# Two pairs of heads per burst of scores and of value products, norms' roots on ScalarE with a Newton step, key scaling on GpSimd, and new orders of the work

**Trace summary.** One profiled execution on the slowest core, in us unless ns is written; L12 is line 12 of the kernel. 1 busy time (PEld: TensorE's weight loads), 2 busy tenths in 40 slices (PEclk: granted clock), 3 DMA queues, 4 the chain that ended last, 5 costly groups with the idle time before them and its releaser, 6 DMA issues. The chain is left out here.

```text
span 3406.9 us, 94080 instructions
## 1 busy us (share of the span) xinstructions
PE 3192.7 (94%) x29920; PEld 2730.4 (80%) x29920; DVE 2806.2 (82%) x8983; ACT 2514.0 (74%) x6928; POOL 2255.4 (66%) x2027
## 2 busy tenths in 40 slices
PE   6996699999999999999999999999999999769978
PEld 5774588888888888888888888888888888757768
DVE  6995588888888888888888888888888888569944
ACT  6884577877778777877778777787777778469932
POOL 5764655689765897667976679855788656266520
PEclk8998899999999999999999999999999999879989
DMA  2100000011000110000100001100010000020000
GB/s 69 51 29 26 19 9 9 4 35 41 20 9 4 32 41 23 5 8 29 40 26 5 8 23 41 32 5 8 22 42 28 8 8 1 3 76 17 11 5 22
DMA packets 37194, 75.99 MB, mean 22 GB/s; under 512 B 6096, under 2 KB 14496, under 8 KB 36800
## 3 DMA queue, kind: packets, MB, share of 16 engines
q0 software_dynamic: 12048, 40.65, 4.2%
q1 hardware_dynamic: 25008, 33.72, 2.9%
HBM read 54.45 MB, written 4.19 MB: 17 GB/s over the span
## 5 line engine op out<-in xcount | busy, mean ns | idle before, releaser
L683 ACT ACTIVATE probs<-probs,nbias,qsc 128x128 f32<-128x128 f32 x1536 | 740.5, 485 | 139.1 <-DVE nbias L468 138.5
L849 POOL TENSOR_TENSOR qk_tok<-qk_tok,rot_tmp 128x512 f32<-128x512 f32 x384 | 493.3, 1285 | 380.3 <-DVE rot_tmp L515 379.8
L842 POOL TENSOR_TENSOR probs<-probs,rinv 128x512 f32<-128x512 f32 x384 | 425.4, 1108 | 215.7 <-DVE rinv L452 215.7
L263 PE MATMUL ps_mm<-wh,xth 128*128 128x512 f32 x1152 | 484.9, 421 | 29.8 <-DVE rot_tmp L515 25.2
L265 PE MATMUL ps_mm<-wh,xtl 128*128 128x512 f32 x1152 | 455.9, 396 | 0.0
L264 PE MATMUL ps_mm<-wl,xth 128*128 128x512 f32 x1152 | 455.2, 395 | 0.0
L462 DVE CUSTOM_DVE_ANT_0 probs<-ps_sim,mask 128x128 f32<-128x128 f32 x1536 | 351.4, 283 | 43.8 <-issue 21.4
L703 ACT ACTIVATE squares<-ps_mm 128x512 f32<-128x512 f32 x384 | 230.3, 600 | 145.5 <-PE ps_mm L265 107.3
L515 DVE TENSOR_TENSOR rot_tmp<-ps_mm,rope 128x256 f32<-128x256 f32 x768 | 286.1, 414 | 41.5 <-POOL qk_tok L849 41.1
L263 PE MATMUL ps_mm<-xnh,wh 128*124 128x256 f32 (+1 forms) x1056 | 305.8, 290 | 6.0 <-DVE xnl L563 2.6
L509 DVE TENSOR_TENSOR qk_tok<-ps_mm,rope 128x512 f32<-128x512 f32 x384 | 262.3, 683 | 51.9 <-ACT squares L703 43.7
(11 more groups left out here) (265 smaller groups left out, 10189.0 us busy)
## 6 DMA issues: line engine op xcount, KB each, us to landing
raw<-in_stack_w POOLq DMA_DIRECT2D x98, 256.0 KB, 3.0
ycur<-y SPq DMA_DIRECT2D x48, 256.0 KB, 2.3
raw<-in_stack_w POOLq DMA_DIRECT2D x22, 248.0 KB, 2.9
a_raw<-in_stack_w POOLq DMA_DIRECT2D x16, 256.0 KB, 3.0
shifted<-y SPq DMA_DIRECT2D x48, 56.0 KB, 1.9
c_raw_int<-in_ffn_w POOLq DMA_DIRECT2D x9, 256.0 KB, 3.1
y<-in_x SPq DMA_DIRECT2D x8, 256.0 KB, 2.8
a_c_in_tile<-in_ctx SPq DMA_DIRECT2D x8, 256.0 KB, 3.0
```

The source lines that it names most:

```text
L263: pe.matmul(out, lhs_h, rhs_h, start=start, stop=False, **kw)
L683: mm = sc.activation(probs[:, r % 2, c, :], probs[:, r % 2, c, :], ACT.Exp, bias=nbias[:, r, c:c + 1], scale=qsc[:, p, c:c + 1], accum_out ...
L842: gp.tensor_tensor(probs[:, r % 2], probs[:, r % 2], rinv[:, r, :].unsqueeze(2).broadcast_to([P, BLOCKS, P]), ALU.mult).then_inc(normed, 1)
L849: gp.tensor_tensor(qk_tok[:, which, t, :], qk_tok[:, which, t, :], rot_tmp[:], ALU.add).then_inc(qk_rotated, 1)
```

**Old kernel.**

| quantity | value |
|---|---|
| median of 3 runs | 3408.89 us (3408.72 to 3412.06) |
| the profiled execution, its own time | 3408.59 us |
| span of its trace | 3406.9 us |
| mean granted TensorE clock | 0.978 of full speed |
| TensorE matmuls busy | 3192.7 us (94%) |
| VectorE busy | 2806.2 us (82%) |
| ScalarE busy | 2514.0 us (74%) |
| GpSimd busy | 2255.4 us (66%) |

**Computes.**

```python
def l2norm(t):
    return t / jnp.maximum(jnp.linalg.norm(t, axis=-1, keepdims=True), 1e-12)
...
def attn_layer(x, Wqkv, qs, ksc, Wo):        # 16 heads of 64
    q, k, v = jnp.split(x @ Wqkv, 3, -1)     # each split into heads
    q = l2norm(q) * qs
    k = l2norm(k) * ksc
    q = q * cos * scale + rotate_half(q) * sin * scale
    k = k * cos * inv + rotate_half(k) * sin * inv
    out = local_attention(q, k, v)           # windows of 64 tokens, each sees itself and the one before
    return out @ Wo
...
def ffn_layer(x, g, bln, W1, b1, W2, b2):
    mu = x.mean(-1, keepdims=True)
    var = ((x - mu) ** 2).mean(-1, keepdims=True)
    xn = (x - mu) / jnp.sqrt(var + 1e-05) * g + bln
    hg = xn @ W1 + b1
    a, gate = jnp.split(hg, 2, -1)
    return a * jax.nn.gelu(gate, approximate=False) @ W2 + b2
```

**Patch.** Scores and value products are issued for two pairs of heads at once: the calls for even pairs return at once, and those for odd pairs do both, into both halves of their PSUM banks. `probsT` has a second buffer for that. The inverse norms are computed as exp(-0.5 ln s) on ScalarE, after a clamp on VectorE, and refined by a Newton step of three operations on VectorE. The key scaling and the bias b2 move from VectorE to GpSimd. The two half-width products of the rotation become one. The buffer for arriving weights has one half in place of two, and a unit is loaded after the one before it is split. ScalarE's table of functions is loaded explicitly after the gelu. All four orders of jobs are new; the diff shows TensorE's, and leaves out those of the other engines and some lines that only pass arguments on. In the last feed-forward phase the row statistics of a sample are taken one step earlier and its normalisation comes first in the step.

```diff
 PE_SLOTS = [
-    [("qk", 4, 1)],
-    [("up", 0, 3), ("tr", 2, 1), ("weigh values", 0, 5), ("scores", 0, 2), ("tr", 3, 1), ("turn probs", 0, 4),
-     ("qk", 5, 1), ("up", 1, 3), ("tr", 4, 1), ("scores", 0, 1), ("weigh values", 0, 4)],
+    [("scores", 0, 6), ("scores", 0, 5), ("weigh values", 0, 8), ("turn probs", 0, 8), ("qk", 1, 1),
+     ("scores", 0, 4), ("wo", 2, 3), ("qk", 2, 1), ("turn probs", 0, 7), ("tr", 7, 2), ("qk", 3, 1),
+     ("turn probs", 0, 6), ("scores", 0, 3), ("weigh values", 0, 7), ("wo", 3, 3), ("tr", 0, 1), ("scores", 0, 2),
+     ("turn probs", 0, 5), ("qk", 4, 1), ("tr", 1, 1), ("weigh values", 0, 6), ("scores", 0, 1),
+     ("weigh values", 0, 5), ("turn probs", 0, 4), ("tr", 2, 1), ("qk", 5, 1), ("wo", 0, 2), ("turn probs", 0, 3),
+     ("tr", 3, 1), ("qk", 6, 1), ("weigh values", 0, 4), ("v", 0, 1), ("xnt", 0, 3), ("weigh values", 0, 3),
+     ("tr", 4, 1), ("turn probs", 0, 2), ("qk", 7, 1), ("v", 1, 1), ("scores", 0, 0), ("gate", 0, 3),
+     ("weigh values", 0, 2)],
     [],
-    [("turn probs", 0, 5), ("qk", 6, 1), ("up", 2, 3), ("qk", 7, 1)],
-    [("weigh values", 0, 6), ("scores", 0, 3), ("turn probs", 0, 5), ("v", 0, 1), ("w2", 0, 3),
-     ("weigh values", 0, 5), ("scores", 0, 2), ("turn probs", 0, 4), ("wo", 2, 2), ("w2_last", 0, 3), ("v", 1, 1),
-     ("wo", 3, 2), ("tr", 5, 1), ("v", 2, 1), ("v", 3, 1), ("xt", 0, 0), ("turn probs", 0, 3),
-     ("weigh values", 0, 4), ("scores", 0, 1), ("tr", 6, 1), ("tr", 7, 1), ("qk", 0, 0), ("weigh values", 0, 3),
-     ("scores", 0, 0)],
-    [("xnt", 0, 2)],
-    [("qk", 1, 0), ("turn probs", 0, 4), ("wo", 0, 1), ("qk", 2, 0), ("weigh values", 0, 4), ("scores", 0, 1),
-     ("tr", 0, 0), ("turn probs", 0, 3), ("qk", 3, 0), ("weigh values", 0, 3), ("gate", 0, 2), ("gate", 1, 2),
-     ("turn probs", 0, 2), ("gate", 2, 2), ("tr", 1, 0), ("scores", 0, 0)],
-    [("wo", 1, 1)],
+    [],
+    [("gate", 1, 3), ("gate", 2, 3), ("tr", 5, 1), ("scores", 0, 2), ("wo", 1, 2), ("up", 0, 3)],
+    [("up", 1, 3)],
+    [("turn probs", 0, 6), ("up", 2, 3), ("v", 2, 1)],
+    [],
+    [("xt", 0, 0), ("weigh values", 0, 8), ("v", 3, 1), ("w2", 0, 3), ("qk", 0, 0), ("w2_last", 0, 3), ("tr", 6, 1)],
 ]
...
-    raw = sb("raw", [P, 2, 512])
+    raw = sb("raw", [P, 512])
...
+    root = sb("root", [P, 2, 16])
+    step_ = sb("step_", [P, 2, 16])
     minus_half = sb("minus_half", [P, 32])
     qsc = sb("qsc", [P, PAIRS, 4])
     qkT = sb("qkT", [P, 2, PAIRS, SEQ])
     v = sb("v", [P, TILES, INNER])
     v_mixed = sb("v_mixed", [P, INNER])
     probs = sb("probs", [P, 2, BLOCKS, P])
-    probsT = sb("probsT", [P, BLOCKS, P])
+    probsT = sb("probsT", [P, 2, BLOCKS, P])
...
         def weigh_values(g, p, m):
 
+            if p % 2 == 0:
+                return
             pe.wait_ge(pt_moved, g + 1)
-            if later(g):
-                pe.wait_ge(otl_ready, g)
+            if later(g, 1):
+                pe.wait_ge(otl_ready, g - 1)
             pe.wait_ge(v_moved, 4 * m + (2 if p < 4 else 4))
             pe.wait_ge(v_mixed_ready, 4 * m + (2 if p < 4 else 4))
-            cols = [slice((2 * p + h) * DH, (2 * p + h + 1) * DH) for h in range(2)]
-            o = [ps_o[h * DH:(h + 1) * DH, 0:SEQ] for h in range(2)]
-            for h in range(2):
-                pe.matmul(o[h][:, 0:P], v[:, 0, cols[h]], probsT[:, h, :], start=True, stop=True)
-            for h in range(2):
-                pe.matmul(o[h][:, P:P + HALF], v_mixed[:, cols[h]], probsT[:, 2 + h, 0:HALF], start=True, stop=True)
-            for h in range(2):
-                pe.matmul(o[h][:, P + HALF:SEQ], v[:, 1, cols[h]], probsT[:, 2 + h, HALF:P], start=True,
-                          stop=True).then_inc(pv_done, 1)
+            for q in range(2):
+                turned = probsT[:, q]
+                cols = [slice((2 * (p - 1 + q) + h) * DH, (2 * (p - 1 + q) + h + 1) * DH) for h in range(2)]
+                o = [ps_o[h * DH:(h + 1) * DH, q * SEQ:(q + 1) * SEQ] for h in range(2)]
+                for h in range(2):
+                    pe.matmul(o[h][:, 0:P], v[:, 0, cols[h]], turned[:, h, :], start=True, stop=True)
+                for h in range(2):
+                    pe.matmul(o[h][:, P:P + HALF], v_mixed[:, cols[h]], turned[:, 2 + h, 0:HALF], start=True, stop=True)
+                for h in range(2):
+                    pe.matmul(o[h][:, P + HALF:SEQ], v[:, 1, cols[h]], turned[:, 2 + h, HALF:P], start=True,
+                              stop=True).then_inc(pv_done, 1)
...
         def scores(g, p, m):
 
 
+            if p % 2 == 0:
+                return
             pe.wait_ge(tr_moved, 8 * m + (4 if p < 4 else 8))
-            if later(g):
-                pe.wait_ge(sim_masked, g)
+            if later(g, 1):
+                pe.wait_ge(sim_masked, g - 1)
             settle(pe)
-            for t in range(TILES):
-                for h in range(2):
-                    rows = slice(h * DH, (h + 1) * DH)
-                    keys = qkT[rows, 1, p, :].rearrange("d (b q) -> d b q", q=HALF)
-                    for e in range(2):
-                        mm = pe.matmul(ps_sim[h][e * HALF:(e + 1) * HALF, t * P:(t + 1) * P],
-                                       qkT[rows, 0, p, t * P + e * HALF:t * P + (e + 1) * HALF],
-                                       keys[:, t:t + 2, :] if e == 0 else keys[:, t:t + 3:2, :], start=True, stop=True)
-                        if t == TILES - 1:
-                            mm.then_inc(sim_done, 1)
+            for q in range(2):
+                for t in range(TILES):
+                    for h in range(2):
+                        rows = slice(h * DH, (h + 1) * DH)
+                        keys = qkT[rows, 1, p - 1 + q, :].rearrange("d (b q) -> d b q", q=HALF)
+                        for e in range(2):
+                            mm = pe.matmul(ps_sim[h][e * HALF:(e + 1) * HALF, q * SEQ + t * P:q * SEQ + (t + 1) * P],
+                                           qkT[rows, 0, p - 1 + q, t * P + e * HALF:t * P + (e + 1) * HALF],
+                                           keys[:, t:t + 2, :] if e == 0 else keys[:, t:t + 3:2, :], start=True, stop=True)
+                            if t == TILES - 1:
+                                mm.then_inc(sim_done, 1)
...
         def mask_and_max(g, p, r, m):
-            dve.wait_ge(sim_done, 4 * g + 4)
+            dve.wait_ge(sim_done, 4 * g + (8 if p % 2 == 0 else 4))
...
         def low_outputs(g, r):
-            dve.wait_ge(oth_ready, g + 1)
-            ve.tensor_tensor(by_tile(otl[:, r, :]), by_parity(ps_o[:, 0:SEQ]), by_tile(oth[:, r, :].bitcast(F32)),
+            dve.wait_ge(oth_ready, g + (2 if r % 2 == 0 else 1))
+            half = ps_o[:, r % 2 * SEQ:(r % 2 + 1) * SEQ]
+            ve.tensor_tensor(by_tile(otl[:, r, :]), by_parity(half), by_tile(oth[:, r, :].bitcast(F32)),
                              ALU.subtract).then_inc(otl_ready, 1)
 
...
-                for s in range(2):
-                    mm = ve.tensor_tensor(tmp4[:, :, s, :], ps4[:, :, 1 - s, :],
-                                          rope[:, which, 1, t, 32 * s:32 * s + 32].unsqueeze(1).broadcast_to([P, 8, 32]),
-                                          ALU.mult)
-                mm.then_inc(rot_part, 1)
+                ve.tensor_tensor(tmp4, ps4[:, :, ::-1, :],
+                                 rope[:, which, 1, t, :].rearrange("p (s d) -> p s d", s=2).unsqueeze(1)
+                                 .broadcast_to([P, 8, 2, 32]), ALU.mult).then_inc(rot_part, 1)
                 if t == 0 and which == 0 and (idx >= 4 or later(m)):
-                    dve.wait_ge(rn_part, 2 * m + (1 if idx >= 4 else 0))
+                    dve.wait_ge(ssc_ready, 2 * m + (1 if idx >= 4 else 0))
                 ve.tensor_reduce(ss[:, which, :].rearrange("p (a b c) -> p a b c", a=4, b=2)[:, :, t, :],
...
-        def norm_keys(m, c):
-
-            dve.wait_ge(rnk_ready, 2 * m + c + 1)
-            dve.wait_ge(qk_rotated, 8 * m + 4 * c + 4)
-            for t in range(TILES):
-                kt = qk_tok[:, 1, t, :].rearrange("p (a c d) -> p a c d", a=4, c=2)
-                ve.tensor_tensor(kt, kt, rn[:, 1, :].rearrange("p (a b c) -> p a b c", a=4, b=2)[:, :, t, :]
-                                 .unsqueeze(3).broadcast_to([P, 4, 2, DH]), ALU.mult).then_inc(kn_ready, 1)
+        def clamp_norms(m, c):
+
+            i = 2 * m + c
+            dve.wait_ge(squares_summed, 8 * m + 4 * c + 4)
+            if later(i):
+                dve.wait_ge(rn_ready, i)
+            settle(dve)
+            ve.tensor_scalar(ssc[:], ss[:], 1e-24, 3.0e38, ALU.max, ALU.min).then_inc(ssc_ready, 1)
+
+        def refine_norms(m, c):
+
+            i = 2 * m + c
+            dve.wait_ge(root_ready, i + 1)
+            ve.tensor_tensor(step_[:], root[:], ssc[:], ALU.mult).then_inc(rn_part, 1)
+            dve.wait_ge(rn_part, 2 * i + 1)
+            ve.scalar_tensor_tensor(out=step_[:], in0=step_[:], scalar=-0.5, in1=root[:], op0=ALU.mult,
```

(209 more changed lines are left out.)

4 lines of the change are left out of this document (2 added, 2 removed).

**Effect.** The kernel needs nearly the same time, 0.17% less.

The changed kernel takes 3403.3 us (median of 11 runs, 3398.9 to 3410.3) where the kernel before takes 3410.1 us. The ratio is 0.9983, with a 95% interval of 0.9975 to 0.9991: the medians differ by 6.8 us, a gain of 0.2%, where 50 us were forecast.

The account below looks back on a forecast made before the run. The prediction took TensorE to set the pace in the six middle layers, busy 990 of 1,000 us. Its sum was 3408.9 - 53 (switches) - 9 (last stage) + 12 (new waits) = 3359 us, between 3328 and 3396 us.

Parts of the forecast that it names:

- fewer switches of TensorE: Middle layers: burst boundaries per sample step fall from 25 to 14, at 0.10 us each over 48 steps, 53 us less.
- the last feed-forward: Last stage: normalised rows computed earlier take away most of TensorE's 15.7 us of waiting for them, 9 us less.
- new waits: Middle steps: a burst starts only when both its pairs are ready, eight such chains a step, 12 us more.
- the work that moves between the other engines: Middle layers: powers, key scaling and rotation products taken from VectorE, ScalarE and GpSimd are mostly off the path, only slack.
- The slower outcome: Middle steps: lumpy ScalarE and VectorE work costs TensorE 0.35 us at eight bursts, 134 us; about 3480 us; slower 0.08.

**Why the prediction was wrong.**

**What was forecast:** 3359 us, between 3328 and 3396 us, from four terms: 53 us less by fewer switches of TensorE, 9 us less in the last feed-forward, 12 us more for new waits, and nothing for the work that moves between the other engines. Measured: 3403.3 us, 6.8 us below the kernel before (ratio 0.9983, 0.9975 to 0.9991).

**The main cause, and the step that failed.** The change also takes away one half of the buffer into which the next layer's weights arrive, and moves each load behind the split before it. The prediction gave this edit no term and didn't mention it: it read GpSimd's 721 busy us in 1,000 as slack, and with it all that the change does to GpSimd's list as off the path. With the two halves put back, and all else of the change kept, the kernel took 3363.4 us in place of 3403.3 us: that edit had eaten 40 us of gain. GpSimd's list is in order, and the normalisation of the probabilities, for which TensorE's transposes wait, stands behind the weight work in it. In the four steps of a layer in which weights are reloaded GpSimd stood still 23 times for 0.7 us before a load could be issued, 16.1 us in all, and 7.0 us for transfers that it had just ordered. TensorE's idle time in those steps was 12.7 us with one half and 5.9 us with two, at the same busy time and a granted clock of 1.00; in the kernel before it was 5.0 us. The Trainium skill, in "Trainium Kernel Development and Optimization", section Best Practices, asks for double-buffering so that transfers overlap with work; this trace agrees, with the numbers above.

The average over 1,000 us hid how unlike the steps are: in the kernel before GpSimd was busy for 192 of 219 us (88%) in four steps with a reload and for 128 of 214 us (60%) in four without. But the busy share alone doesn't explain the loss. In the change it is only 158 of 224 us (70%) in the steps with a reload, and TensorE waits longer there; what counts is when in GpSimd's list the late work stands.

**Fewer switches: the mechanism was right, the term somewhat too large.** The prediction counted 11 fewer boundaries of bursts per step, which the traces confirm (25 and 14), and took 0.10 us for each, 1.1 us per step. A steady step fell from 53.4 to 52.5 us with the same matmuls and no waiting for another engine in either kernel, so by 0.9 us; with the reload left out of both kernels it fell by 1.0 us in every one of the middle steps. Joined scores of two pairs take 1.03 us in place of 1.20, joined value products 1.05 us in place of 1.20. Over a step the scores and value products take 1.20 us less from start to start. The transposes, in their new places, take 0.63 us more and the dense products 0.30 us less, so 0.33 us of it is given back; one count times one price had no place for that. With the bursts taken apart again TensorE's busy time rose by 2.1 us a step for 14 more boundaries, at most 0.15 us each. The Trainium skill states in "TensorEngine Tiling (Array Packing)", section Key Properties, that changing the tiling mode drains TensorE. That fits the switches between the 64 x 64 scores, the 128 x 64 value products and the 128 x 128 rest; no run here separates the mode from other differences of these matmuls.

**New waits in the bursts: the term of 12 us went to the wrong place.** It was set for bursts that must wait for two pairs. In the steady steps of the change TensorE waited for nothing (209.98 of 210.10 us busy), so this term was zero there. With the two halves of the buffer put back, TensorE was idle for 0.9 us more than before in the four reload steps of a layer (5.9 against 5.0 us), 4 to 5 us over the five layers. The waits that cost the gain came from GpSimd's handling of the weights, 40 us, more than three times the 12 us. That the version with two halves lands 4 us from the forecast of 3359 us is in part luck: fewer switches gave less than the 53 us (0.9 us in each of 43 steps is 37 us), the last feed-forward gave more than the 9 us, and the waits cost less than the 12 us. The slower outcome that the prediction priced, 0.35 us more of waiting at each burst, did not show in any steady step.

**Powers, key scaling and rotation products: nothing on the path of the steady steps, as forecast.** There VectorE and GpSimd have 9.5 and 22.6 us less to do per four steps, and TensorE's steps fall by no more than its own order explains. The work that left GpSimd may have done something else: the one-half buffer alone, in the kernel before, cost 136 us (3546.4 us), and inside the change only 40 us. The new orders have other work between the reload units, and GpSimd has less of it; which of the two counts for more was not tried. A third difference is measured: in the kernel before with one half TensorE stood still for up to 5.8 us, its granted clock then fell (0.54 over the next 6.1 us), and its busy time grew by 40 us over the execution. In the change's reload steps no wait was longer than 2.0 us in the four steps read, and the clock stayed at 1.00.

**The last feed-forward: right way, undersized.** It takes 114.6 us in place of 129.4, 15 us less against the 9 of the sum. TensorE's own wait for the normalised rows fell from 15.7 to 6.1 us. The other 5 us are busy time: the same 896 matmuls show 106.5 us in place of 111.4, with seven waits fewer between them and a granted clock of 0.97 in place of 0.96. Which of the two made it, no run isolates.

**What was left out and cancelled:** the stack's first four steps take 13.7 us less and its drain, from the last arriving sample to the last matmul, 15.5 us more. The new lists give scores and value products larger lags, which would lengthen the drain; no run isolates it.

**What to carry to other kernels.**

Read an engine's slack from the kind of step in which it is smallest: a mean over a thousand microseconds that mixes reload steps with quiet ones said 72% for GpSimd, which was at 88% in the reload steps. Even there a busy share says too little, since the change lowered it to 70% and TensorE still waited longer: look at what stands ahead of the work that the critical engine needs. An engine with an in-order list that serves the critical one must never stand still for its own transfer; a second buffer half of 2 KB per partition was worth 40 us here, of the 47 us that the rest of the change had won. When a diff has many parts, give a term to each edit that takes a buffer away or moves a load behind a use, and price it at each place where it runs.

**What the runs showed of the hardware.**

- Between a GpSimd split's end and the issue of a load that depends on it lie 0.7 us of standing still (23 times in four steps, 16.1 us in all), and the issue itself holds GpSimd for another 0.6 us.
- A wait of TensorE can cost more than its length. In the old kernel with one half of the buffer, TensorE stood idle for 5.8 us and then worked at a mean granted clock of 0.54 for 6.1 us, mostly at 1.2 GHz; the four transposes after the wait took 1.11 us in place of 0.60.
- A 256 KB load takes 3.0 us from issue to landing, on the page of both kernels. The Trainium skill, in "DMA: Bandwidth & Descriptors", section Anatomy of one DMA, has a fixed part of about 2.0 us and the bytes at 436 GB/s; the estimate by it is 2.6 us, 0.4 us below what was measured here.
- Joining two bursts of scores or of value products saved 0.15 us of TensorE's time (1.20 us for eight joins in a step), and taking bursts apart added at most 0.15 us of busy time for each boundary. This cost shows as busy time in the records: TensorE is busy for 213.50 of 213.50 us in four steady steps before and for 209.98 of 210.10 us after. A row of waits does not find it; start-to-start distances do.
